# Query tiles in pairs, the first norm on VectorE, V's rest by small products, and new instruction orders in a decoder layer

### What does this kernel compute?

```python
scores = einsum('bid,bjd->bij', x, x)                    # first attention, no projections
x = layernorm(x + einsum('bij,bjd->bid', softmax(scores, axis=1), x))

Q, K, V = x @ w_q.T, ctx @ w_k.T, ctx @ w_v.T            # second attention, 16 heads
s = einsum('bhqd,bhkd->bhqk', Q, K) / sqrt(16)
s = where(mask[:, None], -1e9, s)
x = layernorm(x + merge_heads(softmax(s) @ V) @ w_o.T + b_o)

def feed_forward(x, gamma, w1, b1, w2, b2):              # rms_norm, 256 -> hidden -> 256
    return gelu(rms_norm(x, gamma) @ w1 + b1) @ w2 + b2
light = feed_forward(x, ...)                             # hidden 128
heavy = feed_forward(routed x, ...)                      # hidden 1024; 256 of the 256 tokens are routed: all
x = layernorm(x + light + heavy)
```

### What was edited?

Units are ordered by sequence, group and tile in place of sequence, tile and group, so that the two tiles of a block are neighbours. In the first sequence, queries were made tile by tile (128 columns); now both sequences turn two tiles, copy 512 columns at once and make queries of 256 columns. The first norm's second step moves from ScalarE, with an offset from GpSimd, to VectorE. The second halves of V's last keys were placed by four DMAs; now small products write them beside V, and GpSimd spreads them with a constant mask. The inverse sums are repeated 16 times by ScalarE in place of VectorE. All five compute engines get new orders of their calls.

```diff
 def unit(u):
-    t, gr = divmod(u, GROUPS)
-    b, j = divmod(t, TOK)
+    block, j = divmod(u, TOK)
+    b, gr = divmod(block, GROUPS)
     return b, gr, j
...
 # SyncE
-            sp.wait_ge(turn_cleared, 1)
-            sp.wait_ge(v_copied, SEQS)
-            for r in range(PAIRS):
-                sp.dma_start(v_turn_rest[(r + 1) * BLOCK - FRESH:(r + 1) * BLOCK, :, :, r, 1], v_f[...]
-                             ).then_inc(v_rest_spread, 16)
 # GpSimd
+            def spread_v_rest(b):
+                ...
+                g.tensor_tensor(v_turn_rest[:, b, :, :, 1], v_f[:, b, D:D + BLOCK]..., consts_c[:, BLK_AT:BLK_AT + PAIRS]...,
+                                ALU.mult).then_inc(v_rest_spread, 1)
-            def x1_offset(t):
-                g.tensor_scalar(shift_x1[:, t:t + 1], mean_var[:, A, t, 0:1], rstd[:, A, t:t + 1], -1.0, ALU.mult, ALU.mult)
 # ScalarE
-            def normed_x1(t):
-                s_.activation(x1[:, t], resid[:, t], ACT.Identity, scale=rstd[:, A, t:t + 1], bias=shift_x1[:, t:t + 1])
-            def copy_x1t(i):
-                b, cols, _ = turn_part(i)
-                act.wait_ge(x1_turned, i + 1 if i < TOK else TILES)
-                s_.activation(x1T[:, b, :, cols], turned(i), ACT.Copy).then_inc(x1t_copied, 1)
+            def copy_x1t(b):
+                act.wait_ge(x1_turned, TOK * (b + 1))
+                s_.activation(x1T[:, b], turned, ACT.Copy).then_inc(x1t_copied, 1)
+            def widen(k):
+                act.wait_ge(rows_inverted, k + 1)
+                s_.activation(inv_wide[:, k]..., turn_inv_sum[:, k].unsqueeze(2).to_broadcast([P, TOK * GH, DK]), ACT.Copy)
 # VectorE
+            def a_norm(t):
+                dve.wait_ge(a_rstd, t + 1)
+                v.tensor_scalar(x1[:, t], resid[:, t], mean_var[:, A, t, 0:1], rstd[:, A, t:t + 1],
+                                ALU.subtract, ALU.mult).then_inc(x1_ready, 1)
-            def widen(k):
-                dve.wait_ge(rows_inverted, k + 1)
-                v.tensor_copy(inv_wide[:, k]..., turn_inv_sum[:, k].unsqueeze(2).to_broadcast([P, TOK * GH, DK]))
 # TensorE, in project_v(b), beside the product for V
+                for r in range(PAIRS):
+                    for d in range(DT):
+                        e = t_.matmul(psum[r * BLOCK:(r + 1) * BLOCK, KV_BANK, D:D + BLOCK], ctxT[:, d, b, REST_AT:KEYS],
+                                      wT[:, 2, d].rearrange("p (g q) -> p g q", q=P)[:, :, r * BLOCK + DK:(r + 1) * BLOCK], ...)
 # TensorE, query
-                    e = t_.matmul(query_out(i), wT[:, 0, d, gr * P:(gr + 1) * P], x1T[:, b, d, cols], ...)
+                    e = t_.matmul(query_out, wT[:, 0, d, gr * P:(gr + 1) * P], x1T[:, b, d], ...)
```

The orders around the places that matter most, ahead of the first mask and ahead of the feed-forward part:

```diff
 # VectorE
             a_residual(1)
             a_statistics(1)
             a_moment(1)
+            a_norm(0)
+            a_norm(1)
             a_residual(2)
             a_statistics(2)
             a_residual(3)
             a_moment(2)
             a_statistics(3)
             a_moment(3)
+            a_norm(2)
+            a_norm(3)
             mask_scores(0)
...
 # GpSimd
             shift(7)
-            n_power(0)
             low_w2(0)
-            n_power(1)
-            join_b2()
-            low_w1(1, 0)
+            spread_v(1)
             low_w1(0, 1)
             low_w1(1, 1)
+            n_power(0)
+            n_power(1)
+            b_power(0)
             low_w1(0, 2)
...
 # ScalarE
             high_heavy(0, 0)
             high_heavy(0, 1)
-            high_w1(0, 2)
+            widen(3)
             high_light(0, 0)
-            high_w1(1, 2)
-            copy_inverse(3)
             gelu(0)
             high_hidden(0)
+            high_light(0, 1)
             gelu(1)
-            high_light(0, 1)
-            high_w2(1)
+            copy_inverse(3)
+            high_hidden(1)
             gelu(2)
-            high_hidden(1)
...
 # TensorE
             a_context(2)
+            a_context(3)
             turn_x1(0)
-            a_context(3)
+            turn_x1(1)
+            project_v(0)
             query(0)
-            turn_x1(1)
             score(0)
             query(1)
-            query(2)
             score(1)
-            project_v(0)
+            turn_x1(2)
+            turn_x1(3)
             score(2)
```

More of the change, by code:

```diff
@@ L56 @@
 KV_BANK = 5
-TURN_BANKS = (4, 7, 4)
-QUERIES = TOK * GROUPS + GROUPS
+TURN_BANK = 4
 T_BANK = 5
 PV_BANK = 7
-OUT_BANKS = (4, 4, 4, 4)
 XN_BANKS = ((2, 3), (5, 4))
-UP_BANKS = [(0, 1, 2, 6)[n % 4] for n in range(SEQS * FC)]
+UP_BANKS = (0, 1, 2, 6)
 DOWN_BANKS = (3, 3, 7, 5)
@@ L70 @@
 HM_AT = SMALL
-RM_AT = HM_AT + 2
-CONSTS = HM_AT + 4
+RM_AT, BLK_AT = HM_AT + 2, HM_AT + 4
+CONSTS = HM_AT + 8
 def unit(u):
-    t, gr = divmod(u, GROUPS)
-    b, j = divmod(t, TOK)
+    block, j = divmod(u, TOK)
+    b, gr = divmod(block, GROUPS)
     return b, gr, j
@@ L157, in decoder_layer @@
         psum = stack.enter_context(nc.psum_tensor("psum", [P, BANKS, BANK], F32))
+        turned = psum[:, TURN_BANK, 0:DT * SEQ].rearrange("p (a c) -> p a c", c=SEQ)
+        query_out = psum[:, TURN_BANK, 0:SEQ]
         t_out = psum[:, T_BANK:T_BANK + 2, :].rearrange("p a c -> p (a c)")[:, 0:(PAIRS + 1) * P]
@@ L171, in xn_out @@
             return psum[:, XN_BANKS[b][d], 0:SEQ]
[L173 to L190, removed]
+        proj_out = psum[:, TURN_BANK, 0:D]
         xt_loaded = [sem(f"xt_loaded{d}") for d in range(DT)]
@@ L205, in decoder_layer @@
             sem(n) for n in ("a_scored", "a_max", "a_exp", "a_inv", "a_scaled", "a_ctx", "a_added"))
-        a_stats, a_moments, a_rstd, x1_shift, x1_ready, x1_bo_ready = (
-            sem(n) for n in ("a_stats", "a_moments", "a_rstd", "x1_shift", "x1_ready", "x1_bo_ready"))
+        a_stats, a_moments, a_rstd, x1_ready, x1_bo_ready = (
+            sem(n) for n in ("a_stats", "a_moments", "a_rstd", "x1_ready", "x1_bo_ready"))
         k_done, k_copied, kbd_ready = sem("k_done"), sem("k_copied"), sem("kbd_ready")
@@ L287, in spread_v @@
                                 ALU.mult).then_inc(v_spread, 1)
+            def spread_v_rest(b):
+                pool.wait_ge(consts_loaded, 16)
+                pool.wait_ge(v_copied, b + 1)
+                if b == 0:
+                    pool.wait_ge(turn_cleared, 1)
+                g.tensor_tensor(v_turn_rest[:, b, :, :, 1], v_f[:, b, D:D + BLOCK].rearrange("p (g c) -> p g c", c=DK).unsqueeze(2).to_broadcast(
+                                    [P, GROUPS, PAIRS, DK]),
+                                consts_c[:, BLK_AT:BLK_AT + PAIRS].unsqueeze(1).unsqueeze(3).to_broadcast([P, GROUPS, PAIRS, DK]),
+                                ALU.mult).then_inc(v_rest_spread, 1)
             def set_limit():
@@ L349, in _ @@
             a_power(0)
-            x1_offset(0)
             a_power(1)
-            x1_offset(1)
+            spread_k(0)
             set_limit()
-            spread_k(0)
             add_bo(0)
+            add_bo(1)
             a_power(2)
             a_power(3)
-            x1_offset(2)
-            x1_offset(3)
+            add_bo(2)
+            spread_v(0)
             shift(0)
@@ L363, in _ @@
             shift(2)
-            add_bo(1)
+            low_w1(0, 0)
             shift(3)
-            low_w1(0, 0)
+            spread_v_rest(0)
             shift(4)
-            spread_v(0)
+            low_w1(1, 0)
             shift(5)
+            shift(6)
+            spread_v_rest(1)
+            shift(7)
+            low_w2(0)
             spread_v(1)
-            shift(6)
-            add_bo(2)
-            shift(7)
-            n_power(0)
-            low_w2(0)
-            n_power(1)
-            join_b2()
-            low_w1(1, 0)
             low_w1(0, 1)
             low_w1(1, 1)
+            n_power(0)
+            n_power(1)
+            b_power(0)
             low_w1(0, 2)
-            b_power(0)
+            add_bo(3)
+            low_w1(1, 2)
             low_w2(1)
-            low_w1(1, 2)
             low_w2(2)
-            add_bo(3)
             low_w2(3)
             low_w2(4)
-            low_w2(5)
+            b_power(1)
             n_power(2)
             n_power(3)
-            b_power(1)
+            low_w2(5)
+            b_power(2)
+            join_b2()
+            low_w2(6)
             add_b2(0)
-            b_power(2)
-            low_w2(6)
             low_w2(7)
             low_w2(8)
-            b_power(3)
             add_b2(1)
             add_b2(2)
+            b_power(3)
+            add_b2(3)
             c_power(0)
             c_power(1)
-            add_b2(3)
             c_power(2)
@@ L512, in _ @@
             a_scale(1)
+            a_exponentials(2)
             copy_x(1)
-            a_exponentials(2)
+            a_scale(2)
             a_exponentials(3)
-            a_scale(2)
             a_scale(3)
-            normed_x1(0)
             copy_k()
             copy_x1t(0)
-            normed_x1(1)
+            copy_v(0)
             copy_q(0)
+            copy_q(1)
```

(175 more changed lines are left out.)

86 lines of the change are left out of this document (33 added, 53 removed).

### Where does the old version spend its time?

How to read it: one execution, slowest core, us unless ns; L and a number is a source line. 1 busy time by engine, 2 the same in 40 slices (tenths; PEclk the granted TensorE clock), 3 DMA queues, 4 the chain that set the end, 5 groups by cost and what they waited for, 6 DMA issues and landing times.

```text
span 76.7 us, 1492 instructions; the slowest of 8 cores (75.2 to 76.7 us)
## 1 busy us (share of the span) xinstructions
PE 67.7 (88%) x490; PEld 54.0 (70%) x490; DVE 51.4 (67%) x126; ACT 47.7 (62%) x114; POOL 42.5 (55%) x67
## 2 busy tenths in 40 slices
PE   6987999999999989978986997999999999999600
PEld 2337878778767565646553887999989999999500
DVE  0002349579999999999799606977793287782860
ACT  6101895747897898977954999824986554472000
POOL 5000003796994994945199999954999002600230
PEclk9999999999999999999999999999999999999999
DMA  0879899998100000000000000000000000210012
GB/s 10 172 209 127 212 407 316 332 279 322 42 0 3 7 3 4 4 9 0 4 0 0 0 0 0 0 0 9 0 0 0 0 0 9 68 68 0 0 40 97
DMA packets 2923, 5.28 MB, mean 69 GB/s; under 512 B 996, under 2 KB 1764, under 8 KB 2660
## 3 DMA queue, kind: packets, MB, share of 16 engines
q1 hardware_dynamic: 2916, 5.19, 23.8%
HBM read 4.64 MB, written 0.52 MB: 67 GB/s over the span
## 4 chain that ended last, share of the span: by engine, by line
PE 55%; DVE 21%; DMA 6%; issue 6%; ACT 6%; POOLq 1%; POOL 1%; SPq 0%
PE psum L1074 16%; PE psum L1065 13%; DMA xT<-x_t 6%; PE psum L910 5%; DVE row_sum L657 5%; DVE probs L645 5%; PE psum L886 4%; PE psum L1029 4%; DVE row_max L652 3%; PE psum L973 3%; PE psum L959 3%; PE psum L932 3%; DVE xn L696 2%; ACT L499 2%; PE psum L920 1%
## 5 line engine op out<-in xcount | busy, mean ns | idle before, releaser
L499 ACT ACTIVATE psum<-psum,consts_c 128x256 f32<-128x256 f32 x18 | 8.0, 453 | 8.0 <-PE psum L1065 8.0
L317 POOL TENSOR_TENSOR probs<-probs,row_max 128x616 f32<-128x616 f32 x8 | 9.7, 1216 | 4.6 <-DVE row_max L652 4.5
L724 DVE TENSOR_TENSOR hid_l<-psum,hid_h 128x256 fp32r<-128x256 f32 x18 | 7.2, 414 | 7.0 <-ACT hid_h L505 7.0
L1065 PE MATMUL psum<-xn_h,w_h 128*128 128x256 f32 x36 | 10.7, 298 | 0.6 <-DVE hid_l L724 0.6
L1074 PE MATMUL psum<-w_h,hid_h 128*128 128x256 f32 x36 | 10.4, 288 | 0.1
L1074 PE MATMUL psum<-w_h,hid_l 128*128 128x256 f32 x36 | 10.2, 282 | 0.0
L1074 PE MATMUL psum<-w_l,hid_h 128*128 128x256 f32 x36 | 10.1, 281 | 0.0
L1065 PE MATMUL psum<-xn_l,w_h 128*128 128x256 f32 x36 | 10.1, 281 | 0.0
L1065 PE MATMUL psum<-xn_h,w_l 128*128 128x256 f32 x36 | 10.1, 280 | 0.0
L330 POOL TENSOR_TENSOR rstd<-mean_var,neg_half 128x1 f32<-128x1 f32 x4 | 2.3, 564 | 11.6 <-DVE mean_var L740 11.6
L301 POOL TENSOR_TENSOR rstd<-mean_var,neg_half 128x1 f32<-128x1 f32 x4 | 2.2, 552 | 10.7 <-DVE mean_var L635 10.6
(11 more groups left out here) (93 smaller groups left out, 174.6 us busy)
## 6 DMA issues: line engine op xcount, KB each, us to landing
w_f<-w SPq DMA_DIRECT2D x2, 1152.0 KB, 12.3
wT<-w_att SPq DMA_DIRECT2D x4, 256.0 KB, 7.2
out<-resid SPq DMA_DIRECT2D x4, 128.0 KB, 1.7
rows_b<-rows SPq DMA_DIRECT2D x1, 384.0 KB, 7.2
xT<-x_t SPq DMA_DIRECT2D x2, 128.0 KB, 3.7
xT<-x_t SPq DMA_DIRECT2D x1, 256.0 KB, 5.1
ctxT<-ctx_t SPq DMA_DIRECT2D x1, 256.0 KB, 5.4
v_turn_rest<-v_f SPq DMA_DIRECT2D x4, 6.5 KB
```

Source lines behind the costliest of these rows:

```text
L317: g.tensor_tensor(part, part, row_max[:, u].unsqueeze(2).to_broadcast([P, GH, KEYS]), ALU.subtract).then_inc(shifted, 1)
L499: s_.activation(up_out(n), up_out(n), ACT.Gelu, bias=consts_c[:, c:c + 1]).then_inc(gelu_done, 1)
L724: v.tensor_tensor(hid_l[:, n % RING], up_out(n), hid_h[:, n % RING].bitcast(F32), ALU.subtract).then_inc(hid_low, 1)
L1065: e = t_.matmul(up_out(n), w[:, d, cols], xp[:, b, kind, d], start=(d == 0 and w is w1_h and xp is xn_h), stop=(d == DT - 1 and w is w1_l))
```

### How long did it take before?

| | before |
|---|---|
| median of 3 runs, us | 78.52 |
| time of the profiled execution, us | 78.46 |
| its span on the slowest core (core 5), us | 76.7 |
| spans of the 8 cores, us | 75.2 to 76.7 |
| granted TensorE clock, share of full | 0.986 to 1.000 |
| busy us in the span: PE, VectorE, ScalarE, GpSimd | 67.7, 51.4, 47.7, 42.5 |
| chain of waits: PE, VectorE, DMA, ScalarE | 55%, 21%, 6%, 6% |

### Did it help?

The edit saved 1.2% of the run time.

| | before | after |
|---|---|---|
| median, us | 78.53 | 77.55 |
| time of the profiled execution, us | 78.46 | 77.55 |
| its span on the slowest core, us | 76.7 (core 5) | 75.7 (core 7) |
| busy us in it: PE, VectorE, ScalarE, GpSimd | 67.7, 51.4, 47.7, 42.5 | 68.2, 50.5, 47.0, 41.9 |

The ratio of the times is 0.9876, with a 95% interval from 0.9852 to 0.9900: 0.98 us faster.

A forecast was written before the change was run, and what follows sets the result against it. It took VectorE as the limit of the softmax stretch, then PE alone, so gain comes only through up(4)'s start. +0.3 up to the second rms norm and -0.9 behind it sum to -0.6: 77.9 us, range 76.4 to 79.5.

The forecast's parts named there:

- +0.3 us up to the second rms norm: Start of the second rms norm: +1.4 for the first mask, -1.6 for widenings, +0.5 for GpSimd; near 40.5 us, from 40.25.
- -0.9 us on ScalarE ahead of the first gelu: Behind the second rms norm, ScalarE sheds two w1 copies (0.52 us each) and one inverse copy, gains one widening (some 0.5).
- the 2% to which it gave a chance of 0.62: Whole kernel: time within 2% of before, 0.62; faster by over 2%, 0.22; slower by over 2%, 0.16.
- 1.4 us later: First mask on VectorE: start moves from 17.02 to near 18.4 us, +1.4.
- The first half of the reason: VectorE ahead of the first mask: norms 2 and 3 precede it in order; all four added norms take 2.7 us.
- the query pairs and the small products: PE, query pairs and small products for V's rest: change PE by under 1 us where VectorE is the limit.
- 1.6 us for three widenings off VectorE: VectorE ahead of the second rms norm: three of four removed widenings, 0.538 us each, give back about 1.6 us.
- 0.5 us for GpSimd's low parts ahead of the first power: GpSimd makes two low parts of w1 ahead of the rms norm's first power, which may cost 0.5 us.
- The strongest way to the other side: ScalarE, converting w1 earlier and widening between exponentials, delays exponentials and PE's copies; VectorE idles 2 to 3 us; time 80.5 us.

### Why was the prediction right, and where it was not?

**The forecast and its sum.** The prediction gave 77.9 us (76.4 to 79.5) for 78.5 before, by +0.3 us up to the second rms norm and -0.9 us on ScalarE ahead of the first gelu. Measured were 77.55 us, a ratio of 0.9876 (0.9852 to 0.9900), in the range and within the 2% to which it gave a chance of 0.62. By stages, the end of the second rms norm came 0.09 us earlier (+2.15 and -2.24 us; the first mask differs by 1.5 us and more between the cores of one kernel, so this sum is good to some tenths), and the hand-over from there to the first low hidden part took 4.68 us in place of 5.47, 0.79 less. The rest gave 0.17 us.

**The main cause.** Up to the second rms norm a loss and a gain of over 2 us cancel. Most of the net gain comes behind it (0.79 us), because ScalarE no longer does three things ahead of the first gelu: two conversions of w1 (0.52 and 0.53 us) and a copy of an inverse (0.39), against one widening of 0.42 (the copy that repeats the inverse sums 16 times) that it gained there. PE waited 0.56 us ahead of the fifth `up` for the low hidden part that this gelu feeds, and from then on PE is the limit to the end. With only those three put back into the changed kernel, the hand-over took 5.77 us, PE waited 0.84 us again, and the span was 76.39 us, where the whole change had 75.07 and the kernel before 76.08. With only those three moved in the old kernel, the hand-over fell by 0.80 us and the time from 84.01 to 83.47 us (the slowest cores then at a granted clock of 0.82 to 0.84); 0.31 us of it went into the next stage (26.21 us against 25.90), 0.15 of them into a wait of the first `down` for the light input, which the whole change avoids by another order. The forecast of -0.9 was the right mechanism at nearly the right size.

It isn't all of the gain. From the second rms norm to the last matmul the time fell by 0.94 us in the whole change and by 0.49 with the three calls moved alone. PE also lost a wait of 0.81 us for the second rms norm; it stayed at 0.82 with the three calls moved in the old kernel, and stayed away with them put back in the new one, so other parts of the change removed it, and no run isolates which. And the repayment on VectorE is as necessary: with the widening alone put back on it in the changed kernel, the stage up to the second rms norm grew by 0.85 us, nearly the whole gain of 0.98.

**The first mask was later than forecast, and for another reason.** The prediction put it 1.4 us later, since norms of the third and fourth tile precede it on VectorE and both tiles must be ready for the first score. It came 2.15 us later. The first half of the reason failed as a cause of its own: with the norm put back on ScalarE, the first mask was at 18.66 us, against 18.55, and VectorE stood idle for 3.06 us ahead of it, waiting for PE. The norms of the third and fourth tile, 1.37 us, fill that idle time to its end: they end at 19.27 us on core 7 and the mask starts at 19.28, so they hold it too, but no later than PE does. What holds the mask without them is the pair of tiles and the queue behind it: in the changed kernel the second tile was turned at 15.55 us, the pair copied until 16.62, PE busy with V's product and its small additions until 17.1, the query made and copied, and the first score began at 18.67 us on core 7. The prediction put the query pairs and the small products at nothing, since VectorE would be the limit there; V's product, with the small ones, held the pair's query by 0.44 us (16.62 to 17.06). With the norm on ScalarE and V's product behind the first score the mask came 0.6 us earlier, but the second score then came late, and that kernel was slower (86.28 us beside 83.77). The +1.4 itself was not added up from rows.

**The give-back on VectorE was larger, and not by the widening alone.** The prediction took back 1.6 us for three widenings off VectorE and added 0.5 us for GpSimd's low parts ahead of the first power. The stage from first mask to second rms norm fell by 2.24 us, not by 1.1. That step was mis-sized (the 0.5 had no row behind it) and, as an argument, incomplete:

- Widening alone, in the old orders, shortened the stage by 0.20 us (23.87 to 23.67) and left the time as it was or a little longer, ratio 1.0029 (1.0001 to 1.0057): VectorE shed 1.0 us and waited 0.8 us more for PE and ScalarE. In the changed kernel, the widening put back on VectorE cost 0.85 us (21.63 to 22.48). So it is worth 0.2 us with the old orders and 0.85 with the new ones, and 1.6 with neither. Where the granted clock was 0.82 to 0.84, the stage took 24.05 us with the widening on either engine: VectorE is its limit at the full clock only.
- The loss of 0.5 us to GpSimd's low parts didn't come. The reverse came: both rms norms took 0.41 us each, where they had 0.74 and 0.63. Before, each ran beside a wide GpSimd instruction, and ended 0.15 us after it; after the change, GpSimd computes its two 128x1 powers there. That is 0.56 us, read from the two traces and not tried alone.
- Of the 2.24 us, that leaves some 0.8 us (2.24 - 0.85 - 0.56) to the order of units and calls. Some 0.55 of them are waits of VectorE: its idle time in the stage is 0.77 us in the kernel before and 0.22 in the changed kernel with the widening put back. Which part of the orders did it, no run isolates.

Together the two misses nearly cancelled: +0.75 us at the first mask (2.15 for 1.4) and -1.1 us behind it. That the total was good to 0.35 us is in part luck.

**The strongest way to the other side,** ScalarE holding up exponentials so that VectorE idles 2 to 3 us, didn't happen. VectorE's idle time from first mask to second norm was 0.47 us on core 7, against 0.77 before on core 5, though ScalarE was busy 22.03 of the 24 us from 22 to 46.

### What carries over to other kernels?

Look at the last idle moment of an engine ahead of the list that the bottleneck waits for: work without a deadline that stands behind it (here weight conversions behind 1.07 us of idle time) can be done inside it or earlier. Here that was worth 0.80 us of the hand-over in the old kernel and 1.09 in the new one, more than moving four widenings (2.1 us) between busy engines. Work that leaves the busiest engine pays only as far as the next calls on its list are ready: the same move was worth 0.20 us with one order and 0.85 us with another. When a change adds work to an engine, check first whether it fills a wait: four norms moved to VectorE ahead of the first mask left the time as it was (77.55 us, and 77.53 with them on ScalarE). And try a gain at the clock at which the kernel will run: with the norms on ScalarE the changed kernel took 77.53 us at the full clock, and 84.03, no less than the old kernel's 84.01, where the slowest cores had 0.82 to 0.84 of it.

### What did the runs show of the hardware?

In these traces a wide instruction of GpSimd (128x256 to 128x616) that was running when VectorE started a copy or a tensor-scalar instruction of 128x256 float32 in SBUF held it up. In the kernel before (core 5; start, us, engine, line):

```profile
38.75 0.72 POOL L346 TENSOR_TENSOR w_l<-w_f,w_h 128x256 fp32r<-128x256 f32 x1
...
38.88 0.74 DVE L696 TENSOR_SCALAR xn<-resid_b,mean_var,rstd 128x256 f32<-128x256 f32 x1
...
40.01 0.72 POOL L295 TENSOR_TENSOR b_b<-rows_b 128x256 f32<-128x256 f32 x1
40.25 0.63 DVE L696 TENSOR_SCALAR xn<-resid_b,mean_var,rstd 128x256 f32<-128x256 f32 x1
```

The first norm ends at 39.62, 0.15 us after GpSimd's 39.47, and the second at 40.88, 0.15 us after 40.73. The widening of 128x256 took 0.28 us with GpSimd idle (at 36.76 us) and 0.74 at 27.55 us, where it ended 0.15 us after a shift. So nearly half of its mean of 0.538 us was a wait, and that half of the price the prediction put on it belonged to what GpSimd did at that moment. The Trainium skill, in "SBUF — State Buffer", section "SBUF: two separate sides", says that the two engines share a port pair under "an exclusive lock, not a bandwidth split"; the trace agrees, with those 0.15 us.

The small powers did not block so. In the kernel after (core 7), GpSimd ran two of them, 128x1, from 39.34 to 40.47 us:

```profile
39.34 1.13 POOL L303 TENSOR_TENSOR rstd<-floored,neg_half 128x1 f32<-128x1 f32 x2
```

The first norm ran beside the second power (40.02 to 40.43 us) and took 0.40 us; the next, with GpSimd idle, took 0.41. Here the measurement differs from an exclusive lock: under one, the first norm would have ended after the power's 40.47. On ScalarE the widening took 0.42 us whatever GpSimd did (0.41 to 0.42 in four of four).
